# Routed experts on the tokens that chose them, in place of all experts on all tokens

**Trace summary.** The page is one execution under the profiler, slowest core; times in us unless marked ns, Lnnn a source line. Parts: engine busy times, 40 slices in busy tenths (PEclk is TensorE's granted clock), DMA queues, the critical chain, the costliest instruction groups (busy, mean ns, idle before and its releaser), DMA issues. The chain is left out here.

```text
span 952.9 us, 14592 instructions
## 1 busy us (share of the span) xinstructions
PE 867.4 (91%) x4702; PEld 620.2 (65%) x4702; DVE 517.3 (54%) x1054; ACT 446.9 (47%) x713; POOL 235.2 (25%) x305
## 2 busy tenths in 40 slices
PE   2899999944999999999899999999878899869997
PEld 1444444432788888887688888887645678647775
DVE  4679999677344444444344444444453557764443
ACT  2699999853333333333333333333444444363222
POOL 5634341022233233232223322332110032120000
PEclk9799999976999999999899999999966989969999
DMA  5323323031645444635444444410000000000001
GB/s 176 105 71 104 87 80 89 2 101 35 159 116 116 117 116 116 197 91 139 93 107 106 101 106 102 101 49 0 4 0 1 0 1 1 0 1 1 22 22 44
DMA packets 84495, 68.60 MB, mean 72 GB/s; under 512 B 43457, under 2 KB 75857, under 8 KB 84449
## 3 DMA queue, kind: packets, MB, share of 16 engines
q1 hardware_dynamic: 84160, 68.02, 27.7%
q10 hardware_dynamic: 288, 0.00, 0.0%
HBM read 61.45 MB, written 6.55 MB: 71 GB/s over the span
## 5 line engine op out<-in xcount | busy, mean ns | idle before, releaser
L999 POOL TENSOR_TENSOR act_f<-gated,spread 128x512 f32<-128x512 f32 x96 | 124.2, 1294 | 297.0 <-DVE gated L955 277.9
L961 DVE TENSOR_TENSOR al<-act_f,ah 128x512 fp32r<-128x512 f32 (+1 forms) x104 | 72.0, 692 | 212.3 <-ACT ah L917 212.3
L917 ACT CAST ah<-act_f 128x512 fp32r<-128x512 f32 (+1 forms) x104 | 64.5, 620 | 243.5 <-POOL act_f L999 230.4
L578 PE MATMUL ps<-XH,wh 128*128 128x512 f32 (+1 forms) x416 | 166.9, 401 | 1.4 <-PEq L645 1.4
L580 PE MATMUL ps<-XH,wl 128*128 128x512 f32 (+1 forms) x416 | 166.2, 399 | 0.0
L579 PE MATMUL ps<-XL,wh 128*128 128x512 f32 (+1 forms) x416 | 165.4, 398 | 0.0
L376 ACT ACTIVATE probs<-ps 128x1024 f32<-128x1024 f32 x128 | 129.1, 1022 | 9.1 <-PE ps L324 2.4
L955 DVE TENSOR_TENSOR gated<-silu,ps 128x512 f32<-128x512 f32 (+1 forms) x104 | 71.1, 683 | 39.5 <-ACT silu L909 38.9
L578 PEld LDWEIGHTS ps<-XH,wh 128*128 128x128 f32 (+1 forms) x416 | 78.5, 189 | 20.6 <-issue 1.8
L580 PEld LDWEIGHTS ps<-XH,wl 128*128 128x128 f32 (+1 forms) x416 | 78.2, 188 | 20.7
L579 PEld LDWEIGHTS ps<-XL,wh 128*128 128x128 f32 (+1 forms) x416 | 78.3, 188 | 20.0
(11 more groups left out here) (202 smaller groups left out, 1352.0 us busy)
## 6 DMA issues: line engine op xcount, KB each, us to landing
spread<-comb_dram SPq DMA_DIRECT2D x32, 384.0 KB, 5.3
spread<-comb_dram SPq DMA_DIRECT2D x32, 256.0 KB, 4.8
raw<-L_ffn_wg SPq DMA_DIRECT2D x32, 192.0 KB, 5.5
raw<-L_ffn_wu SPq DMA_DIRECT2D x32, 192.0 KB, 6.0
split_dram<-split SPq DMA_DIRECT2D x16, 256.0 KB, 2.1
k<-split_dram SPq DMA_DIRECT2D x64, 64.0 KB, 2.0
q<-split_dram SPq DMA_DIRECT2D x64, 64.0 KB, 2.0
raw<-L_ffn_wd SPq DMA_DIRECT2D x16, 256.0 KB, 6.0
```

Of the source, the lines that this page charges most:

```text
L578: nc.tensor.matmul(out, lh, rh, start=first, stop=False)
L917: nc.scalar.copy(ah[0:rows, r % 4, :], act_f[0:rows, r % 2, :]).then_inc(act_high, 1)
L961: nc.vector.tensor_tensor(al[0:rows, r % 4, :], act_f[0:rows, r % 2, :], ah[0:rows, r % 4, :].bitcast(F32), ALU.subtract).then_inc(act_low, 1)
L999: nc.gpsimd.tensor_tensor(act_f[:, r % 2, :], gated[:, r % 2, :], spread[:, b, f, SUB * s:SUB * (s + 1)], ALU.mult).then_inc(weighted, 1)
```

**Old kernel.**

| | before |
|---|---|
| time, median of 3 runs | 956.61 us (955.92 to 956.76) |
| span of the profiled execution | 952.9 us |
| TensorE (PE) busy | 867.4 us, 91% |
| VectorE (DVE) busy | 517.3 us, 54% |
| ScalarE (ACT) busy | 446.9 us, 47% |
| GpSimd (POOL) busy | 235.2 us, 25% |
| DMA | 68.60 MB, mean 72 GB/s |

**Task.**

```python
scores = jax.nn.sigmoid(x @ gate_w)                 # x [2048, 256], 32 experts
topk_w, topk_i = jax.lax.top_k(scores, 6)
topk_w = topk_w / (jnp.sum(topk_w, axis=-1, keepdims=True) + 1e-20)
combine = jnp.sum(jax.nn.one_hot(topk_i, 32) * topk_w[..., None], axis=1)
g = jnp.einsum('td,edf->tef', x, wg)                # f = 96
u = jnp.einsum('td,edf->tef', x, wu)
routed = jnp.einsum('tef,efd,te->td', jax.nn.silu(g) * u, wd, combine)
shared = jax.nn.silu(x @ sg) * (x @ su) @ sd        # width 192
return routed + shared
```

**Patch.**

`route` also stores the normalised rows in DRAM, runs the shared expert on all tokens, and makes a plan on the chip: each expert's tokens are given slots in blocks of 128, at most 127 blocks; `rank` and `count` come from matmuls with the 0/1 mask, and a table from slot to token from 96 pairs of one-hot matrices multiplied on TensorE. All expert weights are loaded to SBUF once, as plain float32. `experts` goes over the 127 blocks: GpSimd gathers 128 rows of the normalised tokens by index, TensorE transposes them, multiplies by the gate and up weights of the block's expert (its number read into a register), transposes the hidden values, multiplies by the down weights, and the 128 result rows are stored in DRAM. In `transposed_norm` GpSimd gathers for each tile of tokens six result rows per token, and VectorE adds them to X with their weights. The products of the routed experts are float32 matmuls in place of three float32r ones. Attention and everything after `transposed_norm` are unchanged but for the placement of tensors and semaphores.

The core of the diff, the lines that come in (those that go stand in the functions above):

```diff
+BLOCKS = TOK * TOP // P + EXPERTS - 1
...
+                if mixing is not None:
+                    for t in range(2 * s, 2 * s + 4):
+                        mixing.vector(dve, t)
+                    dve.wait_ge(mixing.mixed, TOP * (2 * s + 4))
...
+        def keep(s):
+            pool.wait_ge(three_ready, 3 * (s // 2) + 2 + s % 2)
+            if s % 2 == 1:
+                pool.wait_ge(fourth_ready, s // 2 + 1)
+            pool.dma_start(kept[256 * s:256 * (s + 1), :].rearrange("(n p) d -> p n d", p=P), xn[:, s % SLOTS, :, :]
+                           ).then_inc(kept_sem[s % SLOTS], 16)
...
+        if mixing is not None:
+            return [(start, PAIRS, lambda s: mixing.gpsimd(pool, s)), (start + 2, PAIRS, norm_fourth)]
...
+def load_experts(sp, w, i):
+    for g in range(EXPERTS // GROUP):
+        of = slice(GROUP * g, GROUP * (g + 1))
+        for n, name in enumerate(("L0_ffn_wg", "L0_ffn_wu")):
+            src = i[name].rearrange("(g e) (k p) f -> g k p e f", e=GROUP, p=P)
+            for k in range(KT):
+                sp.dma_start(w.gate_up[:, of, k, n * F_EXP:(n + 1) * F_EXP], src[g, k]).then_inc(w.loaded, 16)
+        src = i["L0_ffn_wd"].rearrange("(g e) f d -> g f e d", e=GROUP)
+        sp.dma_start(w.down[:, of, :], src[g]).then_inc(w.loaded, 16)
...
+            def shared_up(j):
+                f0 = (j % 2) * FP
+                if j == 0:
+                    pe.wait_ge(split_ready, 1)
+                    pe.wait_ge(norm.low_ready, norm.PAIRS)
+                if j >= 2:
+                    pe.wait_ge(up_ready, j - 1)
+                cols = slice(512 * (j // 2), 512 * (j // 2 + 1))
+                for n in range(2):
+                    for k in range(KT):
+                        mm = product(nc, gate_up(j, n), (guh[:, n, k, f0:f0 + FP], gul[:, n, k, f0:f0 + FP]),
+                                     (c.XH[:, k, cols], c.XL[:, k, cols]), k == 0, k == KT - 1)
+                mm.then_inc(gu_ready, 1)
...
+            def tabulate(t):
+                for k in range(TOP):
+                    n = TOP * t + k
+                    pe.wait_ge(hot_ready, n + 1)
+                    mm = nc.tensor.matmul(table, hot[:, n % RING, 0, :], hot[:, n % RING, 1, :], start=(n == 0),
+                                          stop=(n == TOP * NT - 1))
+                mm.then_inc(tabled, 1)
...
+            shared_up(0)
+            shared_up(1)
+            shared_down(0)
+            shared_up(2)
+            shared_down(1)
             for ch in range(CH):
+                rank_chunk(ch)
+            shared_up(3)
+            shared_down(2)
+            turn_experts()
+            t = 0
+            for j in range(4, 2 * CH):
+                shared_up(j)
+                tabulate(t)
+                tabulate(t + 1)
+                shared_down(j - 1)
+                tabulate(t + 2)
+                t += 3
+            tabulate(t)
+            shared_down(2 * CH - 1)
+            for t in range(t + 1, NT):
+                tabulate(t)
...
+            add(0)
+            dve.wait_ge(counted, CH)
+            nc.vector.tensor_scalar(count_i[:, :], count, float(P - 1), None, ALU.add).then_inc(cum_ready, 1)
+            dve.wait_ge(cum_ready, 1)
+            nc.vector.tensor_scalar(count_i[:, :], count_i[:, :], -P, None, ALU.bitwise_and).then_inc(cum_ready, 1)
+            dve.wait_ge(cum_ready, 2)
+            nc.vector.tensor_copy(ends[:, 0, LEFT:], count_i[:, :]).then_inc(cum_ready, 1)
+            for n in range(5):
+                dve.wait_ge(cum_ready, 3 + n)
+                nc.vector.tensor_tensor(ends[:, (n + 1) % 2, LEFT:], ends[:, n % 2, LEFT:],
+                                        ends[:, n % 2, LEFT - 2 ** n:LEFT - 2 ** n + EXPERTS], ALU.add).then_inc(cum_ready, 1)
+            dve.wait_ge(cum_ready, 8)
+            nc.vector.scalar_tensor_tensor(out=base[:, :], in0=ends[:, 1, LEFT:], scalar=1.0, in1=count_i[:, :],
+                                           op0=ALU.add, op1=ALU.subtract).then_inc(base_ready, 1)
...
+            nc.vector.tensor_tensor(key[:, :, :], rank, base[:, None, :].to_broadcast([P, NT, EXPERTS]), ALU.add).then_inc(key_ready, 1)
...
+            dve.wait_ge(key_ready, 2)
+            for t in range(NT):
+                last = nc.vector.max(top[:, t, :], key[:, t, :])
+            last.then_inc(top_ready, 1)
+            dve.wait_ge(top_ready, 1)
+            flat = top[:, :, :].rearrange("p t k -> p (t k)")
+            nc.vector.tensor_scalar(place_i[:, 0, :], flat, 1.0, None, ALU.subtract).then_inc(place_ready, 1)
...
+            dve.wait_ge(place_ready, 4)
+            dve.wait_ge(split_ready, 2)
+            for t in range(NT):
+                if t >= 2:
+                    dve.wait_ge(tabled, t - 1)
+                for k in range(TOP):
+                    n, at = TOP * t + k, 8 * t + k
+                    nc.vector.tensor_scalar(hot[:, n % RING, 0, :], row[:, :], place[:, 0, at:at + 1], None, ALU.is_equal)
+                    nc.vector.tensor_scalar(hot[:, n % RING, 1, :], row[:, :], place[:, 1, at:at + 1], token[:, t:t + 1],
+                                            ALU.is_equal, ALU.mult).then_inc(hot_ready, 1)
+                if t in (2, 9):
+                    add(1 if t == 2 else 2)
...
+            dve.wait_ge(tabled, NT)
+            nc.vector.tensor_copy(plan.token[:, :], table)
+            add(3)
...
+        @block.gpsimd
+        def _(pool):
+            for b in range(BLOCKS):
+                if b >= RING:
+                    pool.wait_ge(x_turned, b - RING + 1)
+                pool.indirect_dma_start(out=xg[:, b % RING, :], out_offset=None, in_=xn_dram,
+                                        in_offset=bass.IndirectOffsetOnAxis(ap=plan.token[:, b:b + 1], axis=0)
+                                        ).then_inc(gathered[b % RING], 16)
...
+            def store(b, r):
+                sp.wait_ge(y_ready, b + 1)
+                sp.dma_start(y_dram[bass.ds(b * P, P), :], y[:, r, :]).then_inc(stored[r], 16)
...
+            pe.wait_ge(w.loaded, 16 * w.LOADS)
+            of_up, of_down = [], []
+            def expert_of(b, r, of):
+                if r == 0:
+                    of[:] = [pe.value_load(plan.expert[0:1, bass.ds(b + n, 1)], min_val=0, max_val=EXPERTS - 1) for n in range(RING)]
+                return of[r]
+            def turn_x(b, r):
+                pe.wait_ge(gathered[r], 4 * (b - r) + 16)
+                if past(b, 2):
+                    pe.wait_ge(x_lifted, b - 1)
+                for k in range(KT):
+                    mm = nc.tensor.transpose(x_turn(r)[:, k, :], xg[:, r, k * P:(k + 1) * P], c.ident[:, :])
+                mm.then_inc(x_turned, 1)
+            def up(b, r):
+                e = expert_of(b, r, of_up)
+                pe.wait_ge(x_lifted, b + 1)
+                if past(b, 2):
+                    pe.wait_ge(gated, b - 1)
+                for k in range(KT):
+                    mm = nc.tensor.matmul(gate_up(r), xt[:, r, k, :], w.gate_up[:, bass.ds(e, 1), k, :].rearrange("p a f -> p (a f)"),
+                                          start=(k == 0), stop=(k == KT - 1))
+                mm.then_inc(gu_ready, 1)
+            def turn_hidden(b, r):
+                pe.wait_ge(gated, b + 1)
+                if past(b, 2):
+                    pe.wait_ge(h_lifted, b - 1)
+                nc.tensor.transpose(h_turn(r), hidden[:, r % 2, :], c.ident[:, :]).then_inc(h_turned, 1)
+            def down(b, r):
+                e = expert_of(b, r, of_down)
+                pe.wait_ge(h_lifted, b + 1)
+                if past(b, 2):
+                    pe.wait_ge(y_ready, b - 1)
+                nc.tensor.matmul(result(r), ht[:, r, :], w.down[:, bass.ds(e, 1), :].rearrange("p a d -> p (a d)"),
+                                 start=True, stop=True).then_inc(down_done, 1)
+            pipelined(pe, BLOCKS, RING, [(4, up), (3, turn_x), (8, down), (5, turn_hidden)])
...
+            def gate(b, r):
+                act.wait_ge(gu_ready, b + 1)
+                if past(b, 2):
+                    act.wait_ge(gated, b - 1)
+                nc.scalar.activation(silu[:, r % 2, :], gate_up(r)[:, 0:F_EXP], ACT.Silu).then_inc(silu_ready, 1)
+            def keep(b, r):
+                act.wait_ge(down_done, b + 1)
+                if past(b, RING):
+                    act.wait_ge(stored[r], 4 * (b - r))
+                nc.scalar.copy(y[:, r, :], result(r)).then_inc(y_ready, 1)
+            pipelined(act, BLOCKS, RING, [(4, gate), (8, keep)])
...
+            def lift_x(b, r):
+                dve.wait_ge(x_turned, b + 1)
+                if past(b, RING):
+                    dve.wait_ge(gu_ready, b - RING + 1)
+                nc.vector.tensor_copy(xt[:, r, :, :], x_turn(r)).then_inc(x_lifted, 1)
+            def multiply(b, r):
+                dve.wait_ge(silu_ready, b + 1)
+                if past(b, 2):
+                    dve.wait_ge(h_turned, b - 1)
```

(154 more changed lines are left out.)

373 lines of the change are left out of this document (134 added, 239 removed).

**Estimate beforehand.** The prediction took TensorE to bound the experts before and after. Planning 55, experts 305 and gathering back 130 sum to 490 us against some 500 replaced, so 956.6 becomes about 946 us, range 880 to 1045.

**Effect.** Run time went up by 21.6%.

With the change the kernel takes 1162.49 us (median of four runs, 1160.75 to 1165.6) against 956.26 us for the kernel before on the same chip: a ratio of 1.2164, with a 95% interval of 1.2141 to 1.2188. It is 21.6% slower.

A forecast was written before the change was run, and what follows sets the result against it.

The forecast's parts named there:

- The matmul part: Experts' block on TensorE: float32 products of 192 and 256 columns plus three transposes, 0.9 + 0.62 + 0.4, near 1.9 us.
- The 0.4 us: Experts' block: allowance for expert numbers read into registers and for waits, making a block 2.3 us.
- The doubt that the prediction called its largest: Two dependent chains: a block crosses engines six times, and waits can cost clock too; no size given in the sum.
- a full clock in this stage: Experts: TensorE should stay the bound and the clock full, 127 blocks taking 305 us with fill and drain.
- this danger: Waits can cost TensorE clock: after idle time at both ends of the stretch 512 columns took 0.76 and 0.77 us.
- its likeliest case: Whole kernel: 490 us replace 500, so about 946 us; faster by over 0.2% given chance 0.54.
- its bad case: Experts: waits and register reads make a block 3.0 us, adding 89 us, kernel 1035; any slowdown over 0.2% had chance 0.42.
- Planning: End of routing: 12 us short VectorE operations, 38 one-hot operations, 5 adds and barriers; 55 us, shared expert beside on TensorE.
- Gathering back: After the experts: 96 sequential GpSimd gathers, 115 us, plus 15 for first landing and last norm; 130 us in all.
- The estimate for one issue: One indexed GpSimd gather: 1.2 us, twice the 0.59 us of a plain sync-queue issue, as no row priced one.
- the expert's arithmetic shrank as forecast: Experts: about 450 us of experts on every token become 305 us for 127 blocks.
- the step on a block: Experts: a block at 2.3 us, 127 blocks 292 us, with fill and drain 305 us.

**Why the prediction was wrong.**

The prediction was 946 us, range 880 to 1045; the kernel took 1162.49.

**The main cause: the reads of expert numbers into TensorE's registers.** The prediction made a block 1.9 us of matmuls and transposes plus 0.4 us "for expert numbers read into registers and for waits", 305 us for 127 blocks. The matmul part held: a block without a read took 1.74 us at full clock. The 0.4 us were the step that failed. The program reads four numbers in a row before a gate-and-up product and four before a down product, once in four blocks; TensorE stood at them 3.0 and 1.9 us on average, 96.9 and 60.7 us in all, and the experts' stage took 463.6 us. With constant expert numbers (so with the weights of other experts), and every transfer, product and loop trip kept, that stage took 236.0 us and the kernel 934.55 us. So the reads cost 228 us, or 1.79 us a block where 0.4 were allowed for them and all waits together, more than the whole slowdown of 206: with constant numbers the kernel is 2% faster than the one before (934.55 against 956.0). A kernel that takes the right experts without such reads was not tried.

The doubt that the prediction called its largest, the chain that takes a block over the engines six times, cost next to nothing: without reads TensorE was idle 15 us in a stage of 238.

**Stops cost clock as well.** The prediction counted on a full clock in this stage. The 228 us are more than the 157.6 us of stops. In the stage TensorE was busy 292 us and idle 171 us with the reads, and busy 223 us and idle 15 us without them: 69 and 156 us apart. The granted clock was 0.74 from 400 to 700 us, against 1.00 from 400 to 540 us without reads. Both fit operations at half speed after each stop: the block after the two stops of a trip took 2.8 us at a granted clock of 0.50, the block ahead of them 1.74 at 1.00. That TensorE has a full and a half clock, 2.4 and 1.2 GHz, is also what the Trainium skill says ("TensorE: Matmul & The Clock Gate", Part 1); the transposes here agree, two starting 0.21 us before the next product at full clock and 0.42 us at the lower one. The prediction named this danger, but priced it nowhere in its likeliest case; its bad case, a block of 3.0 us, was still too small, since the stage gave 3.65 us a block (463.6 / 127).

**The cost is the row of reads, not the count alone.** With one read before each product, eight in a trip as before, the kernel took 1044.74 us; with two in a row, four in a trip, 1012.83; with one in a row, two in a trip, 951.98. Above the kernel without reads (934.55 us) that is 0.43, 0.61 and 0.27 us for each read; in rows of four it is 0.89. A lone read mostly stopped TensorE 0.3 to 0.4 us, two in a row 1.0, four in a row 1.5 to 3.2.

Rows of the kernel after: the whole run, the four reads before the gate-and-up product at 605.84 us, and the four before the down product at 609.41 (shortest, median and longest ns; start us of the first and the last):

```profile
L1088 PEldq TENSOR_LOAD <-expert_of x256: 293/300/724, 334.5 to 784.0; - x128
```

```profile
L1088 PEldq TENSOR_LOAD <-expert_of x4: 297/408/619, 602.2 to 605.0; - x4
```

```profile
L1088 PEldq TENSOR_LOAD <-expert_of x4: 294/298/308, 606.3 to 608.6; - x4
```

The reads run one after another: the four before the down product started 0.77 us apart on average, the four before the gate-and-up product 0.93, where two of them took 0.62 and 0.52 us in place of 0.30; why these two were slower is not shown. The first read of a row starts while TensorE still works (at 602.2 us, its last transpose ended at 602.62), and that much of it is hidden. In the run with one read before each product, the product at 506.33 us has this read ahead of it:

```profile
L1087 PEldq TENSOR_LOAD <-expert_of x1: 304/304/304, 505.4 to 505.4; - x1
```

From the first read's start to the product it is 0.9 us here, with one read; 1.7 us with two (504.3 to 505.98 in the run with two in a row); 3.1 and 3.6 us with four. What of it does not show is the work that TensorE still has when the first read starts: 0.4 us ahead of the product at 605.84, some 0.5 ahead of the one at 506.33, some 0.8 ahead of the one at 609.41. Each further read adds 0.7 to 0.9 us, and nothing is left to cover it. The Trainium skill ("DMA: Bandwidth & Descriptors", Latency and other measured facts) gives a floor of about 600 ns for a `tensor_load`. The trace does not agree for the load alone, 0.29 us at the least; from one read to the next, register operations included, it is 0.7 to 1.0 us.

**Planning was put at 55 us beyond the old routing and took 95.** The prediction summed VectorE's operations only. One part was off the list: VectorE first adds the shared expert's result of the first chunk, and only then starts the plan. Rows of VectorE's timeline in the kernel after:

```profile
246.68 0.29 DVE L969 TENSOR_TENSOR comb<-comb,total 128x128 f32<-128x128 f32 x1
263.22 1.28 DVE L975 SCALAR_TENSOR_TENSOR X<-ps,gate,X 128x1024 f32<-128x1024 f32 x1 [16.25 <-PE ps L844]
266.50 0.19 DVE L980 TENSOR_SCALAR count_i<-ps 128x32 int32<-128x32 f32 x1 [1.99 <-PE ps L857]
```

It waited 16.25 us for TensorE, which itself waited 23.3 us in seven places of this stage for GpSimd's part of the shared expert. Whether the order alone is worth that much was not tried. The one-hot matrices took 52 us (273.8 to 326.1) and not 38. Nine of the 192 operations ran 1 us longer than the rest, beside GpSimd (the last section shows two of them), and two additions of 1.28 us and 3.3 us of waits stood between them. The scores were also ready later, since the norm's rows had to be stored while the expert weights filled the DMA engines (share 0.98); with the loads issued after the stores the kernel took 1152.88 us, 10 less.

**Gathering back was put at 130 us and took 152.** The estimate for one issue was 1.2 us. Rows of GpSimd's and VectorE's gathers back in the kernel after (count; shortest, median and longest ns; first and last start):

```profile
L1190 POOL DMA_INDIRECT yk<-y_dram,slot x96: 942/957/2469, 792.4 to 921.2; - x96
L1199 DVE SCALAR_TENSOR_TENSOR X<-yk,weight_of,X x96: 474/485/545, 803.9 to 926.5; 128x256 f32<-128x256 f32 x96
```

From first to last start 95 issues took 128.8 us, 1.36 us each: about 0.96 us busy and 0.30 us between, now and then more. With the issues cut to 32 (two of a token's six results, used three times each) the kernel took 1114.46 us, 48 less. The mechanism, issue in sequence on one engine, was right; one issue took 13% more than estimated, and the tail of 22 us rather than 15 makes up the rest of this stage.

What held: stores of result rows and gathers of blocks hid behind TensorE, the expert's arithmetic shrank as forecast, and the weight preparation hid below the gathers back. The steps on planning and gathering back missed by 40 and 22 us; the step on a block missed by 159.

**What to carry to other kernels.**

A value that an engine reads into a register is an operation with a duration of its own on that engine's sequencer, and no group of busy time counts it: look for idle time that ends by "issue" at equal distances, and ask the trace for the line of the read. If such reads can't be avoided, don't put several in a row in front of the engine that bounds the kernel; one before each product cost half of what four in a row did. When a change swaps regular work for less but indexed work, price every sequential issuer (here GpSimd's indexed transfers at 1.36 us each), and what the stage that shrinks must pay for.

**What the runs showed of the hardware.**

In the loop that makes the one-hot matrices most operations of VectorE took 0.25 or 0.30 us, but nine of the 192 took 1.26 to 1.33. They start with an operation of GpSimd, as the timelines of the two engines in the kernel after show for two of them:

```profile
281.65 1.26 DVE L1025 TENSOR_SCALAR hot<-row,place,token 128x128 f16<-128x128 f16 x1
282.83 1.30 DVE L1024 TENSOR_SCALAR hot<-row,place 128x128 f16<-128x128 f16 x1
```

```profile
281.57 1.29 POOL L781 TENSOR_TENSOR act_f<-act_f,up_s 96x512 f32<-96x512 f32 x1 [8.51 <-ACT up_s L923]
282.82 1.26 POOL L785 TENSOR_TENSOR al<-act_f,ah 96x512 fp32r<-96x512 f32 x1
```

VectorE's operation ends when GpSimd's does. The Trainium skill ("SBUF — State Buffer", Who interferes with whom) says that `tensor_scalar` can enter a mode in which VectorE uses the pair of ports that it shares with GpSimd, and that whoever issues first holds the pair for the whole instruction. These rows agree: GpSimd's operations started 0.08 and 0.01 us earlier, and VectorE's lasted about 1 us longer than their neighbours.
